# Three rounded products in place of the full-precision second layer for the last six experts, in a fused attention and mixture-of-experts kernel

### What does this kernel compute?

```python
x = x + attention(layernorm(x))
xf = layernorm(x)
logits = xf @ wr + br
topk_vals, topk_idx = top_k(logits, 2); gates = softmax(topk_vals)
h = gelu(einsum('nd,edh->enh', xf, w1) + b1[:, None, :], approximate=False)   # first layer, 4 experts
y = einsum('enh,ehd->end', h, w2) + b2[:, None, :]                            # second layer
c = einsum('eh,ehd->ed', gelu(b1), w2) + b2
out = einsum('nk,nkd->nd', gates, y_sel - c_sel + c_sum)                      # the 2 chosen experts of a row
x = x + out
```

### Which lines change?

- The second layer of experts 2 and 3 of batch 14 and of all four experts of batch 15 (`split_downs`) is computed by `c_downs_split`: for each of the 4 chunks of an expert three float32r matmuls (high x high, high x low, low x high) take the place of one float32 matmul.
- `w2` is split once on VectorE (`w2_parts`), in three parts in steps 2, 3 and 5 of the last batch's attention: 4, 8 and 4 chunks of 128 columns.
- The hidden tiles are split in the tail: ScalarE copies each chunk to a rounded high part (`c_high`), VectorE subtracts it (`c_low`). The high parts have a ring of two experts (`hid_hi`); those of the last expert have a place of their own, where the chunks of batch 15's expert 0 were.
- The new tiles lie in the memory of tiles whose last use is over by then (`until_tail`); `hid_lo` lies over `hid`.
- In the last batch all four banks of the scores take first-layer results, where before the last three chunks took two of them.
- The last expert's gated columns are no longer added on GpSimd: `c_turn_last` transposes them as four matmuls that accumulate over the transposed sum of the first three.

```diff
+        W2_PARTS = ((0, 4), (4, 12), (12, 16))
+        def high_of(i, c):
+            return hid_lo[:, c, :] if i == 5 else hid_hi[:, (i * C + c) % (2 * C), :]
+        split_downs = [(B - 2, 2), (B - 2, 3)] + [(B - 1, e) for e in range(E)]
-        def up_bank(k):
-            return k % C if k < UP_SPREAD else 2 + k % 2
+        def up_bank(b, k):
+            return k % C if k < UP_SPREAD or b == B - 1 else 2 + k % 2
...
+            def c_downs_split(i, bank):
+                (b_of, e), (of, dst) = split_downs[i], banks[bank]
+                pe.wait_ge(of.free, of.next("down", b_of, e))
+                pe.wait_ge(w2_split, len(W2_PARTS))
+                for c in range(C):
+                    n, high, low = e * C + c, high_of(i, c), hid_lo[:, e * C + c, :]
+                    pe.wait_ge(hid_low, i * C + c + 1)
+                    pe.matmul(dst[:], w2hi[:, n, :], high, start=(c == 0), stop=False)
+                    pe.matmul(dst[:], w2hi[:, n, :], low, start=False, stop=False)
+                    ins = pe.matmul(dst[:], w2lo[:, n, :], high, start=False, stop=(c == C - 1))
+                ins.then_inc(of.full, 1)
+            def c_turn_last(bank):
+                of, dst = banks[bank]
+                down = bank_of("down", b, E - 1)
+                pe.wait_ge(of.free, of.next("turned", b))
+                pe.wait_ge(summed, (E - 1) * (b + 1) - 1)
+                for k in range(T):
+                    pe.matmul(dst[:, k * P:(k + 1) * P], yT[:, k * P:(k + 1) * P], idn[:], start=(k == 0), stop=False,
+                              skip_group_check=True)
+                pe.wait_ge(down.free, down.at["down", b, E - 1])
+                for k in range(T):
+                    ins = pe.matmul(dst[:, k * P:(k + 1) * P], gate_cols[(E * b + E - 1) % NG][:, k * P:(k + 1) * P], idn[:],
+                                    start=False, stop=True, skip_group_check=True)
+                ins.then_inc(of.full, 1)
...
             c_ups(0)
-            c_downs(b - 1, 2, "y")
+            c_downs_split(0, "y")
             c_gates(b)
             c_ups(1)
-            c_downs(b - 1, 3, "v")
+            c_downs_split(1, "v")
             c_ups(2)
             c_turn(b - 1, "y")
-            c_downs(b, 0, "v")
+            c_downs_split(2, "v")
             c_ups(3)
-            c_downs(b, 1, "y")
-            c_downs(b, 2, "v")
-            c_downs(b, 3, "y")
-            c_turn(b, "v")
+            c_downs_split(3, "y")
+            c_downs_split(4, "v")
+            c_downs_split(5, "y")
+            c_turn_last("v")
...
+            def w2_parts(part):
+                n, end = W2_PARTS[part]
...
+                v.tensor_copy(w2hi[:, n:end, :], w2s[:, n:end, :]).then_inc(w2_high, 1)
+                v.wait_ge(w2_high, part + 1)
+                v.tensor_tensor(w2lo[:, n:end, :], w2s[:, n:end, :], w2hi[:, n:end, :].bitcast(F32), ALU.subtract).then_inc(w2_split, 1)
+            def c_low(i):
+                for c in range(C):
+                    n, high = split_downs[i][1] * C + c, high_of(i, c)
+                    v.wait_ge(hid_high, i * C + c + 1)
+                    v.tensor_tensor(hid_lo[:, n, :], hid[:, n, :], high.bitcast(F32), ALU.subtract).then_inc(hid_low, 1)
...
+                    if not ahead and m in (2, 3, 5):
+                        w2_parts((2, 3, 5).index(m))
...
             ranked = c_logits(b)
+            c_low(0)
             c_gated(b - 1, 1)
             c_gates(b, ranked)
+            c_low(1)
             c_gates_turned(b)
             c_gated(b - 1, 2)
+            c_low(2)
             c_gated(b - 1, 3)
+            c_low(3)
             c_add(b - 1)
             c_gated(b, 0)
+            c_low(4)
+            c_low(5)
             for e in range(1, E):
                 c_gated(b, e)
             c_add(b)
...
+            def c_high(i):
+                b_of, e = split_downs[i]
+                if i >= 2:
+                    user = split_downs[2] if i == 5 else split_downs[i - 2]
+                    of = bank_of("down", *user)
+                    act.wait_ge(of.full, of.at[("down", *user)])
+                for c in range(C):
+                    act.wait_ge(gelued, UPS * b_of + e * C + c + 1)
+                    act.copy(high_of(i, c), hid[:, e * C + c, :]).then_inc(hid_high, 1)
...
             c_columns(B - 1)
+            c_high(0)
             c_logits(B - 1)
+            c_high(1)
             for k in range(UPS):
                 c_up(B - 1, k)
+                if k == 2 * C - 1:
+                    c_high(2)
+                if k == 3 * C - 1:
+                    c_high(3)
+                    c_high(4)
+            c_high(5)
...
-            for e in range(1, E):
+            for e in range(1, E - 1):
                 c_sum(b, e)
```

More of the change, by code:

```diff
@@ L114, in layer @@
         qdiag = [sb(f"qdiag{i}", [KP, QUADS, HQ, N // 2], F32R) for i in range(2)]
-        stage = sb("stage", [P, M, 3, BS], F32R)
         keys = [sb(f"keys{i}", [KP, M, QUADS, KEYS], F32R) for i in range(2)]
-        vals = [sb(f"vals{i}", [P, M, KEYS]) for i in range(2)]
         qsum = sb("qsum", [P, M])
@@ L126, in layer @@
         crank = sb("crank", [P, M])
-        selected = sb("selected", [P, HD * ROW])
         index = [sb(f"index{i}", [P, 1], U32) for i in range(2)]
         ties = sb("ties", [P, B])
-        vaug = [sb(f"vaug{i}", [P, H, VW]) for i in range(3)]
         rmax = [sb(f"rmax{i}", [P, 2, P], BF16) for i in range(2)]
@@ L134, in layer @@
         nmax = [sb(f"nmax{i}", [P, BS], BF16) for i in range(2)]
-        prob = [sb(f"prob{i}", [P, H, BS]) for i in range(2)]
         oT = sb("oT", [P, HQ, P])
@@ L165, in layer, with shared @@
         gmax, gsumr = sb("gmax", [P, 1]), sb("gsumr", [P, 1])
-        hid = sb("hid", [P, E * C, N])
+        with ExitStack() as until_tail:
+            def shared(name, shape, dt=F32):
+                return until_tail.enter_context(nc.sbuf_tensor(name, shape, dt))
+            hid = shared("hid", [P, E * C, N])
+            stage = shared("stage", [P, M, 3, BS], F32R)
+            selected = shared("selected", [P, HD * ROW])
+            vals = [shared(f"vals{i}", [P, M, KEYS]) for i in range(2)]
+            vaug = [shared(f"vaug{i}", [P, H, VW]) for i in range(3)]
+            prob = [shared(f"prob{i}", [P, H, BS]) for i in range(2)]
+        hid_lo = sb("hid_lo", [P, E * C, N], F32R)
+        w2hi, w2lo = sb("w2hi", [P, E * C, D], F32R), sb("w2lo", [P, E * C, D], F32R)
+        hid_hi = sb("hid_hi", [P, 2 * C, N], F32R)
         w1_landing = hid[:, 2 * E:3 * E, :]
@@ L218, in layer @@
         gate_in = [sem(f"gate_in{i}") for i in range(NG)]
+        w2_high, w2_split, hid_high, hid_low = (sem(n) for n in ("w2_high", "w2_split", "hid_high", "hid_low"))
         dve_step, tie_most, tie_turned = sem("dve_step"), sem("tie_most"), sem("tie_turned")
@@ L225, in layer, with up_before @@
         UPS = E * C
-        def up_bank(k):
-            return k % C if k < UP_SPREAD else 2 + k % 2
-        def up_before(k):
-            return next((i for i in reversed(range(k)) if up_bank(i) == up_bank(k)), None)
+        W2_PARTS = ((0, 4), (4, 12), (12, 16))
[4 more added lines that the diff above has]
+            return k % C if k < UP_SPREAD or b == B - 1 else 2 + k % 2
+        def up_before(b, k):
+            return next((i for i in reversed(range(k)) if up_bank(b, i) == up_bank(b, k)), None)
         def times(b, ring):
@@ L433, in c_up @@
             def c_up(b, k):
-                e, c, i = k // C, k % C, up_bank(k)
+                e, c, i = k // C, k % C, up_bank(b, k)
                 if k == 0:
@@ L439, in c_up @@
                     pe.wait_ge(w1_split, e + 1)
-                if up_before(k) is not None:
-                    pe.wait_ge(gelued, UPS * b + up_before(k) + 1)
+                if up_before(b, k) is not None:
+                    pe.wait_ge(gelued, UPS * b + up_before(b, k) + 1)
                 elif b == B - 1:
@@ L896, in c_gated @@
                 v.scalar_tensor_tensor(dst[:], src[:], mT[:, e:e + 1], gate_cols[i][:], ALU.add, ALU.mult).then_inc(of.free, 1)
+            def w2_parts(part):
+                n, end = W2_PARTS[part]
+                if part == 0:
+                    v.wait_ge(table_out, 16 * B)
+                    for half in range(2):
+                        v.wait_ge(sel_out[half], 16 * B)
+                    last = bank_of("values", B - 2, M - 1)
+                    v.wait_ge(last.full, last.at["values", B - 2, M - 1])
+                v.tensor_copy(w2hi[:, n:end, :], w2s[:, n:end, :]).then_inc(w2_high, 1)
[6 more added lines that the diff above has]
+                    v.tensor_tensor(hid_lo[:, n, :], hid[:, n, :], high.bitcast(F32), ALU.subtract).then_inc(hid_low, 1)
             def c_add(b):
@@ L1164, in c_up @@
                     act.wait_ge(of.full, of.at["down", b - 1, k // C])
-                act.activation(hid[:, k, :], up_ps[up_bank(k)], ACT.Gelu, bias=b1s[:, k:k + 1]).then_inc(gelued, 1)
```

(1 more changed line is left out.)

### What does the profiler show before the change?

The page is one execution under the profiler, slowest core; times in us unless marked ns, Lnnn a source line. Parts: engine busy times, 40 slices in busy tenths (PEclk is TensorE's granted clock), DMA queues, the critical chain, the costliest instruction groups (busy, mean ns, idle before and its releaser), DMA issues.

```text
span 841.4 us, 23562 instructions
## 1 busy us (share of the span) xinstructions
PE 800.5 (95%) x9326; PEld 539.3 (64%) x9326; DVE 515.3 (61%) x1526; ACT 469.2 (56%) x772; POOL 174.2 (21%) x176
## 2 busy tenths in 40 slices
PE   2688999999999999999999999999999999999995
PEld 1466766766666676766667676766667676666662
DVE  6577467575666657575766757575665757555311
ACT  1355655748465574846556484655647475564640
POOL 5113303113130311303031120313122031202111
PEclk9899999999999999999999999999999999999998
DMA  4999636657364655747465563746557273740220
GB/s 143 223 229 260 156 102 156 160 134 189 123 157 144 169 146 137 180 132 163 143 161 145 155 175 118 172 142 160 139 169 181 100 177 116 176 119 3 63 64 15
DMA packets 187186, 121.90 MB, mean 145 GB/s; under 512 B 123689, under 2 KB 169649, under 8 KB 187073
## 3 DMA queue, kind: packets, MB, share of 16 engines
q1 hardware_dynamic: 184768, 107.77, 49.9%
q0 software_dynamic: 2304, 12.58, 4.7%
HBM read 78.24 MB, written 42.08 MB: 143 GB/s over the span
## 4 chain that ended last, share of the span: by engine, by line
PE 88%; ACT 5%; DMA 2%; DVE 2%; issue 1%; SPq 0%; POOLq 0%; POOL 0%; DVEq 0%
PE y_ps L456 25%; PE o_ps L386 9%; PE s_ps L338 8%; PE s_ps L282 6%; PE s_ps L284 6%; PE s_ps L283 6%; PE s_ps L371 5%; ACT hid L1165 4%; PE o_ps L398 4%; PE v_ps L362 3%; PE v_ps L418 2%; PE a_ps L291 2%; PE v_ps L456 2%; PE a_ps L429 2%; PE v_ps L410 2%; PE v_ps L355 1%
## 5 line engine op out<-in xcount | busy, mean ns | idle before, releaser
L456 PE MATMUL y_ps<-hid,w2s 128*128 128x512 f32 x480 | 234.7, 599 | 0.0
L1122 ACT ACTIVATE prob<-s_ps 128x1024 f32<-128x1024 f32 x128 | 131.2, 1025 | 138.9 <-PE s_ps L371 137.9
L1165 ACT ACTIVATE hid<-s_ps,b1s 128x512 f32<-128x512 f32 x256 | 171.6, 689 | 41.0 <-PE s_ps L284 38.3
L777 DVE TRANSPOSE_TENSOR_REDUCE rmax<-s_ps 128x16 bf16<-128x512 f32 x256 | 168.2, 699 | 37.6 <-PE s_ps L338 37.3
L1291 POOL TENSOR_TENSOR yT<-yT,gate_cols 128x512 f32<-128x512 f32 x48 | 61.1, 1274 | 262.0 <-DVE gate_cols L896 262.0
L282 PE MATMUL s_ps<-xnhi,w1hi 128*128 128x512 f32 x256 | 113.4, 443 | 1.4
L456 PEld LDWEIGHTS y_ps<-hid,w2s 128*128 128x128 f32 x480 | 83.6, 193 | 44.7 <-issue 40.0
L386 PEld LDWEIGHTS o_ps<-prob,vaug 128*32 128x32 f32 x4096 | 63.8, 110 | 63.2 <-issue 44.1
L284 PE MATMUL s_ps<-xnhi,w1lo 128*128 128x512 f32 x256 | 100.8, 394 | 0.0
L283 PE MATMUL s_ps<-xnlo,w1hi 128*128 128x512 f32 x256 | 100.8, 394 | 0.0
L786 DVE TENSOR_REDUCE nmax<-v_ps 128x64 bf16<-128x256 bf16 x128 | 54.1, 422 | 75.3 <-PE v_ps L362 74.0
(11 more groups left out here) (172 smaller groups left out, 1031.1 us busy)
## 6 DMA issues: line engine op xcount, KB each, us to landing
gate_cols<-gates SPq DMA_DIRECT2D x64, 256.0 KB, 4.3
kv_table<-stage SPq DMA_DIRECT2D x16, 768.0 KB, 4.1
keys<-kv_table SPq DMA_DIRECT2D x48, 256.0 KB
qdiag<-q_table SPq DMA_DIRECT2D x128, 96.0 KB
kv_chosen<-selected SPq DMA_DIRECT2D x32, 384.0 KB, 4.4
keys<-kv_chosen SPq DMA_DIRECT2D x96, 128.0 KB, 2.9
q_table<-qpair SPq DMA_DIRECT2D x16, 512.0 KB, 3.1
xs<-in_x SPq DMA_DIRECT2D x16, 256.0 KB, 5.7
```

The lines of the kernel that those rows point to most:

```text
L456: ins = pe.matmul(dst[:], w2s[:, n, :], hid[:, n, :], start=(c == 0), stop=(c == C - 1))
L777: v.tensor_reduce(rmax[m % 2][:, :, half * P // 2:half * P // 2 + HH].rearrange("p k h -> p h k"), s_ps[m % 2][:, half * N:(half + 1) * N] ...
L1122: act.activation(prob[m % 2][:].rearrange("p h s -> p (h s)"), s_ps[m % 2][:], ACT.Exp, scale=SCALE).then_inc(exped, 1)
L1165: act.activation(hid[:, k, :], up_ps[up_bank(k)], ACT.Gelu, bias=b1s[:, k:k + 1]).then_inc(gelued, 1)
```

### What were the times without the change?

| what | value |
|---|---|
| time, median of 3 runs | 840.49 us (840.01 to 843.06) |
| the profiled execution's own time / its span | 843.32 us / 841.4 us |
| TensorE (PE) busy, share of the span | 800.5 us, 95% |
| VectorE (DVE) busy | 515.3 us, 61% |
| ScalarE (ACT) busy | 469.2 us, 56% |
| GpSimd (POOL) busy | 174.2 us, 21% |
| second-layer matmuls into y (line 456) | 480 instructions, 234.7 us, 25% of the chain that ended last |
| TensorE, 789.6 to 830.0 us of the span | busy in 40.3 of 40.4 us |
| TensorE, 830.0 to 841.4 us of the span | busy in 1.2 of 11.4 us |

### What did the forecast say?

TensorE was taken to bound the tail, then a chain of VectorE, GpSimd and TensorE. The terms, -5.3 + 0.7 + 0.3 + 0.5 = -3.8 us, were taken as 4.1 us: 836.4 us, 8 times in 10 between 835.0 and 838.5.

### Did it help?

New time over old: 0.9966, so close to no change.

| | before | changed |
|---|---|---|
| median, 22 runs each | 841.75 us (839.56 to 844.58) | 838.90 us (835.25 to 844.53) |
| ratio | | 0.9966, 95% interval 0.9952 to 0.9981 |
| compared again, 18 and 7 runs | 842.11 us | 837.50 us, ratio 0.9947, interval 0.9919 to 0.9976 |
| the profiled execution's own time / its span | 843.32 / 841.4 us | 837.73 / 835.9 us |

The kernel became faster by 0.34%, 2.9 us (interval 1.6 to 4.0 us). The forecast was 836.4 us, between 835.0 and 838.5; the measured 838.90 us lies outside.

A forecast was written before the change was run, and what follows sets the result against it.

The forecast's parts named there:

- Six experts save 3.8 us (3.43 us to 2.8 us each).: Tail, TensorE: twelve rounded 512-column terms of 0.23 us replace an expert's 3.43 us float32 second layer; six experts save 3.8 us.
- Dropping GpSimd at the end saves 1.31 us, since the transposition stays.: After the last expert: GpSimd's 1.31 us on the chain is dropped, while the transposition stays.
- A fourth PSUM bank for the last batch's first layer saves 0.2 us at most.: Tail: the fourth bank removes a small wait for ScalarE, 0.2 us at most.
- A wait of 0.3 us before batch 14 is transposed, since its last gate multiplication stands behind a subtraction.: Tail: 0.3 us added before the transposition of batch 14, whose gated columns now stand behind a subtraction on VectorE.
- A wait of 0.7 us before the last expert, whose bank VectorE frees behind its last subtractions.: End of tail: VectorE subtracts ScalarE's late high parts before freeing bank y, which the last expert needs; 0.7 us added.
- Splitting w2 on VectorE delays the row maxima of the last attention by 0.5 us.: Step 3: the split takes VectorE about 1.8 us where it idles 1.25 us; step 4's row maxima come 0.5 us late.
- the feared slow case: Subtractions take twice the assumed time; VectorE sets the last four experts' pace, delays attention by 2 us; kernel ends at 842 us.
- the 0.3 us by which the sum was raised for waits that overlap others: Whole sum: the gain of 3.8 us was taken as 4.1 us because the waits partly overlap others.

### Why was the prediction right in direction and wrong in time?

The main cause of the gain is the second layer of the last six experts in three rounded terms. With float32 put back for these experts, and the splits that it makes needless left out, the tail (from the first second-layer matmul behind the last attention to the last residual addition) grew from 39.02 to 42.29 us, and 3.27 of the 4.53 us that the tail had become shorter were gone. This rests on the traces, where the tail repeats within 0.02 us; the medians, 2.6 us under before with float32 put back and 2.9 us for the changed kernel, have an uncertainty of about 2 us between them and do not show it.

Point by point, the prediction's sum against what the traces show:

- **Six experts save 3.8 us (3.43 us to 2.8 us each).** Twelve rounded terms in place of an expert's float32 matmuls: right in kind, a little small in size. Twelve terms take 2.73 us, 0.70 us less per expert and 4.2 us in all before the waits. The Trainium skill, "FP8 and Floating Point Precision", section "TensorE Precision Notes", says that true FP32 makes four passes through the array (high and low parts in all four combinations). The trace agrees: 3.43 us for sixteen passes is 0.214 us each, beside 0.23 us for a term, so leaving out low by low saves 0.70 of 3.43 us, a fifth and not the full quarter.
- **Dropping GpSimd at the end saves 1.31 us, since the transposition stays.** This term was mis-sized. The transposition did not stay: it became a matmul with the identity that accumulates, and four of those take 1.16 us where four transpositions took 0.63 us. With the sum put back on GpSimd the stretch from the last gate multiplication to the last addition was 2.90 us, against 2.00 us, so 0.90 us is saved.
- **A fourth PSUM bank for the last batch's first layer saves 0.2 us at most.** It brought 0.36 us: with float32 terms but all four banks, the tail up to the last gate multiplication was 40.29 us against 40.65 before, and moving the tiles alone left the tail as it was (43.54 against 43.55 us).
- **A wait of 0.3 us before batch 14 is transposed, since its last gate multiplication stands behind a subtraction.** It was there, and larger: the stretch from the second layer of batch 14's last expert through that transposition, 6.67 us before, lost 0.19 us where the terms alone would have taken away 0.70 us, so about 0.5 us went to it. With the gate multiplication put ahead of the subtraction, the wait vanished and the tail was 0.48 us shorter.
- **A wait of 0.7 us before the last expert, whose bank VectorE frees behind its last subtractions.** Too large. The prediction had the last high parts near 823 us; ScalarE copies a chunk in 0.54 us and was done at 821.05 us, VectorE subtracts one in 0.62 us and was done at 822.02 us. The expert before took 2.90 us up to the start of the last one, where twelve terms take 2.73 us: 0.17 us of wait.
- **Splitting w2 on VectorE delays the row maxima of the last attention by 0.5 us.** It was 0.24 us, and with the split left out 0.23 us of it were gone.

Summed, the parts that the change touches got 4.3 us shorter, where the prediction said 3.8 and took 4.1. Its mechanism held, apart from the transposition. That the total came so near is partly luck: 0.4 us too little for the terms and 0.4 us too much for the end cancel, waits of 1.5 us turned out as 0.9, and the 0.3 us by which the sum was raised for waits that overlap others stood on no row. Added up, the terms as measured give 4.6 us; the other 0.3 us is spread over the stretches of batch 15 and has no cause assigned. With this local gain the feared slow case (subtractions at twice the 0.65 us assumed) never came near.

The step that failed is the last one, from the gain to the time: 840.49 us less 4.1 us. It took 840.49 us, the median of three runs, as a fixed point and a range of only 3.5 us around the result. Over 22 runs the unchanged kernel's median is 841.75 us, 1.26 us higher. The other 1.24 us of the miss is that the medians of those runs differ by 2.85 us, not by 4.1. For those the runs show no place in the kernel. Two comparisons of the same pair gave 2.9 and 4.6 us. Weighted by the inverse squares of their intervals, they make 3.2 us (2.1 to 4.3). The changed kernel scattered with a standard deviation of 2.5 us, the one before with 1.5 us (2.2 and 1.9 us in the later comparison), and among nine traces the first row maxima of batch 2 came anywhere from 106.28 to 109.29 us, with equal work ahead of them, while the 634 us that follow varied by 0.7 us and the tail of one kernel (two executions of the changed one) by 0.02 us. The forecast gain of 4.1 us lies just outside the first interval, 1.6 to 4.0 us, and inside the second and the two together. Part of the scatter goes with the clock: over 126 executions, 0.01 less of mean granted clock went with 2.0 us more within a group. But the changed kernel and the one before had the same mean clock where the record has it for both (0.984), so why the medians show 2.9 us where the traces have 4.3 stays open; chance alone is not excluded. Whether moving five tiles adds to the start was tried: moving them alone made 1.0014 and 0.9997 of the time, and putting them back in the changed kernel made it 0.7 us faster with six and seven runs. Neither shows a cost; together the first two exclude only one above 1.5 us.

### What carries over to other kernels?

Where TensorE is busy without a gap, replacing float32 matmuls by three rounded terms pays by the difference of the two times only if the engines that make the parts stay off the chain; look at what stands behind each new step in their lists, not only at their totals. An accumulating matmul with the identity is not the transposition instruction: price it by its own rows (1.16 us for four here, against 0.63 us). A median of three runs is a weak base for a forecast of half a per cent; compare the granted clocks of the executions too, find in the trace which stretch varies, and compare the rest by landmarks, where 0.2 us can be read.

### What did the runs show of the hardware?

- **A sum on GpSimd and subtractions on VectorE, all with two SBUF inputs, slow each other down.** In the kernel with the gate multiplication ahead of the subtraction, the sum took 1.67 us where it takes 1.29. It started at 809.79 us, within the first subtraction (0.68 us, from 809.62); the second subtraction, from 810.22 us, took 1.78 us instead of 0.68 and ended 0.55 us behind the sum, and the later ones took 0.68 us again. The Trainium skill, "SBUF — State Buffer", section "SBUF: two separate sides", calls the port pair that the two engines share an exclusive lock, held for an instruction's whole length, against which a VectorE instruction with two SBUF inputs counts too. The trace agrees: one subtraction lost 1.1 us, nearly the length of a sum, and the sum lost 0.4 us, about what was left of the subtraction that had started before it.
- **A transposition and a float32 matmul with the identity of the same shape, 128x128, differ:** 0.63 us for four in four instructions, 1.16 us for four in eight.
- **The start of this kernel varies by 3 us over nine executions with the same work,** at granted clocks of 0.74 to 0.91 over the first 40 us, and the lower clock did not go with the later end of the start: 0.74 with 108.00 to 108.49 us, 0.91 with 106.28 to 109.29 us. What orders it was not tried. For the whole span, the lower mean clock did go with the longer time (2.0 us for 0.01, over 126 executions).
